# Routing part of the tokens inside the attentions instead of after them

## What was changed

The first stage of routing is split. In attention a, tiles 0 to 7 are routed in the slots 60 to 93 of a schedule that ends at slot 105: group 0 wholly, with its first 6 sends, and group 1 up to the exponent and `one_more`. In attention b, all routing in its last batch concerns tiles 0 to 11: groups 0 and 1 wholly, with 22 sends, and group 2 up to its score, spread over the 24 units of that batch. The experts stages do the rest in a new order of their own, so 58 and 42 sends remain in them. To make room, attention a's weights, `qk`, `tmp`, `xn` and `xT` lie over the buffers of the expert weights and of the routing, and the expert weights are loaded once the last tile's q and k have been turned; in attention b, routing takes over an arena of buffers that only the preparation of batches uses.

The diff, cut to its core:

```diff
+SCORED, PLACED, EARLY = 3, 2, 22
+SENT_A = 6
...
+    def __init__(self, nc, ctx, sb, xs_d, tag, arena=None):
...
+            if arena is not None:
+                return arena.take(shape, dt)
...
+        early = sb["Wgu"][:, :, :, :].rearrange("p c e n -> p (c e n)")
+        wqkv = early[:, 0:6 * D].rearrange("p (c n) -> p c n", c=2)
...
+        half = NT * ROW // 2
+        tmp = r.rows[:, :, :].rearrange("p t r -> p (t r)")[:, half:half + TJ * QK].rearrange("p (j n) -> p j n", j=TJ)
+        late = r.hot[:, :, :, :].rearrange("p t k e -> p (t k e)")[:, TJ * K * E:]
+        xn = late[:, 0:2 * D].rearrange("p (i n) -> p i n", i=2)
+        xT = late[:, 2 * D:4 * D].rearrange("p (i c n) -> p i c n", i=2, c=2)
+        xr = buf("xr", [P, 2, 2, 2, P])
+        qk = early[:, 6 * D:6 * D + TJ * QK].rearrange("p (j n) -> p j n", j=TJ)
...
+        R_STATS, R_VAR, R_STD, R_INVERT = [60, 71], [63, 74], [66, 76], [68, 78]
+        R_TURN, R_KEEP, R_LOGIT, R_EXP, R_ONE = [72, 76, 82, 84], [73, 77, 83, 85], [78, 90], [79, 91], [80, 93]
+        R_LOG, R_SOFT, R_ROOT, R_TOP, R_RANK, R_TAKE, R_POS = [81], [82], [83], [85], [88], [89], [90]
...
+            sp.wait_ge(sb["filled"], 16 * NB)
+            sp.wait_ge(qkT_psum, NT)
             sp.dma_start(sb["Wgu"][:, :, :, :], sb["gate_up_d"].rearrange("(c p) e n -> p c e n", p=P)
...
+            pool.wait_ge(sb["filled"], 16 * NB)
+            for k in range(SENT_A):
+                r.send(pool, k // (TJ * K), k % (TJ * K))
...
+            def keep_pair(k):
+
+                act.wait_ge(xr_psum, k + 1)
+                wait(act, r.lg_psum, TJ * (k // 2))
+                act.activation(xr[:, k % 2], p_xr, ACT.Copy).then_inc(xr_ready, 1)
...
+                for q in at(slot, R_STD):
+                    r.deviation(act, q)
+                for k in at(slot, R_KEEP):
+                    keep_pair(k)
+                for q in at(slot, R_EXP):
+                    r.exponent(act, q)
+                for q in at(slot, R_LOG):
+                    r.logarithm(act, q)
+                for q in at(slot, R_ROOT):
+                    r.root(act, q)
+                for q in at(slot, R_TAKE):
+                    r.take_ranks(act, q)
...
+            def turn_pair(k):
+
+                pe.wait_ge(r.xn_ready, 2 * k + 2)
+                bank_read()
+                for i in range(2):
+                    for c in range(2):
+                        mm = pe.transpose(p_xr[:, i, c, :], r.rows[:, 2 * k + i, c * P:(c + 1) * P], ident)
+                mm.then_inc(xr_psum, 1)
+                issued["xr"] += 1
+
+            def logits(q):
+
+                if q == 0:
+                    pe.wait_ge(r.in_ready, 32)
+                bank_read()
+                for j in range(TJ):
+                    r.logit(pe, TJ * q + j, xr[:, j // 2, j % 2])
+                issued["lg"] += 1
+
+            def ranks(q):
+
+                bank_read()
+                r.ranks(pe, q)
+                issued["rank"] += 1
...
+                for q in range(len(R_STATS)):
+                    if 0 <= slot - R_STATS[q] < TJ:
+                        t = TJ * q + slot - R_STATS[q]
+                        v.wait_ge(x_added, t + 1)
+                        r.tile_stats(v, t)
+                    if slot == R_VAR[q]:
+                        r.variance(v, q)
+                    if slot == R_INVERT[q]:
+                        r.invert(v, q)
+                    if 0 <= slot - R_INVERT[q] < TJ:
+                        r.standardise(v, TJ * q + slot - R_INVERT[q])
+                for q in at(slot, R_ONE):
+                    r.one_more(v, q)
+                for q in at(slot, R_SOFT):
+                    r.softplus(v, q)
+                for q in at(slot, R_TOP):
+                    v.wait_ge(r.in_ready, 32)
+                    r.top_experts(v, q)
+                for q in at(slot, R_POS):
+                    v.wait_ge(r.zeroed, 2)
+                    r.positions(v, q)
...
+        TURN_AT, KEEP_AT = [0, 0, 4, 6, 13, 15], [0, 0, 4, 7, 14, 16]
+        LOGIT_AT, EXP_AT, ONE_AT = [2, 8, 17], [3, 9, 19], [4, 10, 20]
+        LOG_AT, SOFT_AT, TOP_AT = [4, 10], [5, 11], [6, 14]
+        RANK_AT, TAKE_AT, POS_AT = [11, 16], [12, 17], [13, 18]
...
+            r.clear(pool)
+            for k in range(EARLY):
+                r.send(pool, k // (TJ * K), k % (TJ * K))
...
+            def route(u):
+
+                for q in at(u, EXP_AT[:SCORED]):
+                    r.exponent(act, q)
+                for q in at(u, LOG_AT[:PLACED]):
+                    r.logarithm(act, q)
+                for k in at(u, KEEP_AT[:2 * SCORED]):
+                    keep_pair(k)
+                for q in at(u, LOG_AT[:PLACED]):
+                    r.root(act, q)
+                for q in at(u, TAKE_AT[:PLACED]):
+                    r.take_ranks(act, q)
...
+                if not more:
+                    for q in range(SCORED):
+                        r.deviation(act, q)
+                    route(0)
...
+            def logits(q, placed):
+
+                wait(pe, r.lg_ready, 2 * q)
+                wait(pe, r.rank_ready, placed)
+                pe.wait_ge(xr_ready, 2 * q + 2)
+                for j in range(TJ):
+                    r.logit(pe, TJ * q + j, xr[:, j // 2, j % 2])
+
+            def route(u):
+
+                if u == LOGIT_AT[0]:
+                    pe.wait_ge(r.in_ready, 32)
+                for k in at(u, TURN_AT[:2 * SCORED]):
+                    turn_pair(k)
+                for q in at(u, LOGIT_AT[:SCORED]):
+                    logits(q, len([w for w in RANK_AT[:PLACED] if w < u]))
+                for q in at(u, RANK_AT[:PLACED]):
+                    wait(pe, r.lg_ready, 2 * len([w for w in LOGIT_AT[:SCORED] if w <= u]))
+                    wait(pe, r.rank_ready, q)
+                    r.ranks(pe, q)
...
                 pe.wait_ge(m_read, NMB * b + NMB)
+                if not more:
+                    route(0)
                 pe.wait_ge(max_rows, 16 * b + 16)
...
+            def norm(q):
+
+                r.invert(v, q)
+                for t in range(TJ * q, TJ * q + TJ):
+                    r.standardise(v, t)
+
+            def route(u):
+
+                for q in at(u, ONE_AT[:SCORED]):
+                    r.one_more(v, q)
+                for q in at(u, SOFT_AT[:PLACED]):
+                    r.softplus(v, q)
+                for q in at(u, TOP_AT[:PLACED]):
+                    r.top_experts(v, q)
+                for q in at(u, POS_AT[:PLACED]):
+                    r.positions(v, q)
...
+                    for q in range(SCORED):
+                        for t in range(TJ * q, TJ * q + TJ):
+                            r.tile_stats(v, t)
+                        r.variance(v, q)
+                        if q >= 1:
+                            norm(q - 1)
+                    norm(SCORED - 1)
+                    v.wait_ge(r.in_ready, 32)
+                    v.wait_ge(r.zeroed, 2)
...
+        ORDER = {None: [0, 1, 2, 3], "a": [2, 3, 0, 1], "b": [3, 0, 1, 2]}[stage]
+        SENT = {None: 0, "a": SENT_A, "b": EARLY}[stage]
...
+            for k in range(SENT, NT * K):
+                r.send(pool, k // (TJ * K), k % (TJ * K))
...
+            elif stage == "b":
+                last = NB - 1
+                r.deviation(act, last)
+                for i in range(TJ):
+                    keep_tile(act, i)
+                for q in range(PLACED, last):
+                    if q >= SCORED:
+                        r.logarithm(act, q)
+                        r.root(act, q)
+                    r.take_ranks(act, q)
+                r.exponent(act, last)
+                r.logarithm(act, last)
+                r.root(act, last)
+                for i in range(TJ, 2 * TJ):
+                    keep_tile(act, i)
+                sigmoid_shared(0)
+                r.take_ranks(act, last)
+                for b in range(1, NB):
+                    if b + 1 < NB:
+                        for i in range(TJ * (b + 1), TJ * (b + 2)):
+                            keep_tile(act, i)
+                    sigmoid_shared(b)
...
+            elif stage == "b":
+                last = NB - 1
+                for i in range(TJ):
+                    turn_tile(pe, i)
+                for q in range(PLACED, last):
+                    ranks(q, last)
+                logits(pe, last)
+                for i in range(TJ, 2 * TJ):
+                    turn_tile(pe, i)
+                shared_up(pe, 0)
+                ranks(last, NB)
+                for b in range(1, NB):
+                    if b + 1 < NB:
+                        for i in range(TJ * (b + 1), TJ * (b + 2)):
+                            turn_tile(pe, i)
+                    shared_up(pe, b)
+                    if b == 1:
+                        spread_plan()
+                    shared_down(pe, b - 1)
+                shared_down(pe, NB - 1)
...
+            if stage == "a":
+                for q in (2, 3):
```

(120 more changed lines are left out.)

288 lines of the change are left out of this document (204 added, 84 removed).

## The program it belongs to

```python
x = x + attn_a(layernorm(x))          # 4 batches of 512 tokens, 16 heads, scores**4, causal
x = x + ffn(layernorm(x))
x = x + attn_b(layernorm(x))          # softmax, causal
x = x + ffn(layernorm(x))

def ffn(flat):                        # K = 4 of E = 32 experts, I = 128
    scores = sqrt(softplus(flat @ router_w.T))
    _, idx = top_k(scores + expert_bias, K)
    topv = take_along_axis(scores, idx); topv = topv / topv.sum()
    out = sum over experts e of p[:, e] * clamped_swiglu(flat, w[e])
    return out + clamped_swiglu(flat, shared weights)
```

## Where the time went without the edit

| what | value |
|---|---|
| median of 3 runs | 1356.07 us (1354.28 to 1365.26) |
| profiled execution | 1358.45 us, span 1356.8 us |
| PE busy | 1010.7 us, 74% |
| DVE busy | 758.9 us, 56% |
| ACT busy | 578.6 us, 43% |
| POOL busy | 437.6 us, 32% |
| mean granted TensorE clock | 0.842 |
| sends of experts a, L365 | 64, 63.5 us busy, 46.7 us idle before them |
| sends of experts b, L365 | 64, 62.1 us busy, 46.6 us idle before them |

### One profiled run, no edit

One profiled execution on the slowest core, in us unless ns is written; L12 is line 12 of the kernel. 1 busy time (PEld: TensorE's weight loads), 2 busy tenths in 40 slices (PEclk: granted clock), 3 DMA queues, 4 the chain that ended last, 5 costly groups with the idle time before them and its releaser, 6 DMA issues. The chain is left out here.

```text
span 1356.8 us, 22777 instructions
## 1 busy us (share of the span) xinstructions
PE 1010.7 (74%) x6816; PEld 689.6 (51%) x6816; DVE 758.9 (56%) x2362; ACT 578.6 (43%) x1068; POOL 437.6 (32%) x469
## 2 busy tenths in 40 slices
PE   4798998996555889991669859869695455999970
PEld 2344554554332778881435625536354233788860
DVE  4656465644664466662795662733804662666547
ACT  2465565663540344441416617337163520444440
POOL 1312121310477255565201102002000674455660
PEclk8787798977567899996788979989986676999995
DMA  9999990003122434433400023000003223444428
GB/s 364 414 414 414 414 384 2 1 1 127 55 104 100 123 119 142 144 111 116 164 2 3 1 100 160 1 3 0 2 3 130 84 108 105 128 131 138 145 57 309
DMA packets 71731, 180.53 MB, mean 133 GB/s; under 512 B 12002, under 2 KB 41650, under 8 KB 70844
## 3 DMA queue, kind: packets, MB, share of 16 engines
q1 hardware_dynamic: 56264, 145.08, 29.2%
q0 software_dynamic: 15360, 34.13, 7.1%
HBM read 73.56 MB, written 113.97 MB: 138 GB/s over the span
## 5 line engine op out<-in xcount | busy, mean ns | idle before, releaser
L541 ACT ACTIVATE s_a_sb<-ps 128x1024 f32<-128x1024 f32 x96 | 84.4, 881 | 93.2 <-PE ps L714 93.2
L1744 POOL DMA_INDIRECT results<-rows_mix_a_sb,toi_mix_a_sb x96 | 94.7, 987 | 89.8 <-ACT rows_mix_a_sb L1681 71.1
L1744 POOL DMA_INDIRECT results<-rows_mix_b_sb,toi_mix_b_sb x96 | 95.4, 994 | 86.6 <-ACT rows_mix_b_sb L1681 68.0
L714 PE MATMUL ps<-qT_a_sb,kT_a_sb 32*128 32x256 f32 (+1 forms) x768 | 108.3, 405 | 9.0 <-ACT kT_a_sb L593 5.5
L1200 ACT ACTIVATE pr_b_sb<-ps 128x1024 f32<-128x1024 f32 x96 | 84.2, 882 | 64.5 <-PE ps L1323 52.6
L863 DVE TENSOR_TENSOR pr_a_sb<-s_a_sb 128x1024 f32<-128x1024 f32 x64 | 61.6, 962 | 85.6 <-POOL s_a_sb L504 78.7
L504 POOL TENSOR_SCALAR_AFFINE_SELECT s_a_sb<-s_a_sb 128x512 f32<-128x512 f32 x64 | 50.1, 783 | 167.8 <-ACT s_a_sb L541 167.5
L1460 DVE TENSOR_REDUCE nm_b_sb<-ps 128x2 f32<-128x256 f32 (+3 forms) x128 | 94.6, 816 | 1.4 <-PE ps L1298 1.1
L1634 PE MATMUL ps<-Wgu_sb,xT_mix_a_sb 128*128 x384 | 94.2, 390 | 0.0
L714 PEld LDWEIGHTS ps<-qT_a_sb,kT_a_sb 32*128 32x128 f32 x768 | 68.2, 207 | 50.3 <-issue 35.2
L1114 POOL TENSOR_TENSOR qk_b_sb<-qk_b_sb,stk_b_sb 128x512 f32<-128x512 f32 x16 | 19.0, 1185 | 230.1 <-ACT stk_b_sb L1171 230.0
(11 more groups left out here) (364 smaller groups left out, 2348.0 us busy)
## 6 DMA issues: line engine op xcount, KB each, us to landing
dispatched<-wqkv_a_sb SPq DMA_DIRECT2D x4, 16896.0 KB, 94.6
Wgu_sb<-gate_up SPq DMA_DIRECT2D x2, 8448.0 KB, 51.3
xs_mix_a_sb<-dispatched SPq DMA_DIRECT2D x96, 132.0 KB
xs_mix_b_sb<-dispatched SPq DMA_DIRECT2D x96, 132.0 KB
Wgu_sb<-results SPq DMA_DIRECT2D x8, 1024.0 KB, 13.5
Wd_mix_a_sb<-down SPq DMA_DIRECT2D x1, 4224.0 KB, 13.5
Wd_mix_b_sb<-down SPq DMA_DIRECT2D x1, 4224.0 KB
xT_all_mix_b_sb<-results SPq DMA_DIRECT2D x8, 512.0 KB, 6.6
```

The source lines that it names most:

```text
L541: act.activation(s2[:, u % 3, :, 0:w], scores[u % 2][:, :, 0:w], ACT.Square).then_inc(s_read, 1)
L714: mm = pe.matmul(scores[u % 2][:, i, 0:w], kT[r:r + 32, b % 2, chunk, i % 2, mt * P:(mt + 1) * P], qT[r:r + 32, b % 2, chunk, qc * 256 + o ...
L1744: pool.indirect_dma_start(y_d, CLS(ap=toi[:, p % RING, i:i + 1], axis=0), ys[:, p % RING, i, :], None, bounds_check=NRES - 1, oob_is_err=F ...
```

## Measured

The kernel now needs 2.8% less time.

The changed kernel takes 1320.74 us, median of 4 runs (1315.19 to 1330.64), against 1360.66 us for the kernel before in the same comparison: ratio 0.9721, 95% interval 0.9676 to 0.9767. The forecast was 1313 us, range 1285 to 1335. The profiled execution of the changed kernel took 1330.64 us, the longest of its four, so its rows show less gain (1356.8 - 1329.0 = 27.8 us of span) than the medians do.

The account below looks back on a forecast made before the run. Routing in each experts stage was taken as bound by GpSimd's sends. Savings of 51 us (experts b) and 27 (experts a), less 25 (attention b) and 10 (attention a), gave 43 us saved: 1313 us, range 1285 to 1335.

Parts of the forecast that it names:

- The main cause: Both experts stages: GpSimd's first send waits 27.4 us, 64 sends take about 81 us; about 117 us a stage.
- Experts b, 66 us forecast: Experts b to its first pair: 42 sends in 53 us, 9 us behind, 4 us of waits; 51 us saved.
- 9 us behind them: Experts b: the first pair of expert tiles runs 9 us after the sends.
- 4 us of waits for positions: Experts b: sends wait 4 us for positions of groups 2 and 3, whose arithmetic must fit ahead of them.
- Experts a, 90 us forecast: Experts a to its first pair: 58 sends, 73 us plus 9, and 8 for routing, shared expert and plan; 27 saved.
- Attention b's last batch, 25 us forecast: ScalarE paces 24 units; some ten table loads of 1.28 us, small passes and a later start add about 25 us.
- the later start forecast: Attention b's last batch: units start a little later, as rows are standardised and turned first; within the 25 us.
- Attention a, 10 us forecast: Attention a: more slack in its last slots and fewer table loads, so routing adds only about 10 us.
- The strongest rival: Routing waits stretch both attention tails by 40 us each, shared expert and plan delay pairs: 1360 us; no separate chance given.

Follow-up runs that it names:

- first half of the change: Attention a and experts a as changed, attention b and experts b as in the kernel before; 1346.81 us against 1364.68, ratio 0.9891.
- second half of the change: Attention b and experts b as changed, attention a and experts a as in the kernel before; 1343.18 us against 1366.90, ratio 0.9817.

## Looking back

### Why the prediction was right in the sum and not in every step

**The main cause, and it was forecast.** The kernel gets faster because, in both experts stages, the path ran through GpSimd's 64 sends and a wait of 27.4 us ahead of the first one, and the change starts them with the stage and hides some of them in the attention. Experts b reached its first pair in 67.8 us instead of 115.1, experts a in 86.0 instead of 116.6. With the 22 early sends of attention b put back into experts b alone, the first pair came at 89.2 us and the kernel took 1351.56 us, ratio 0.9884 instead of 0.9721. So 21 us of experts b's gain are the hidden sends and 26 the first wait. How the gain of experts a divides was not tested; its sends start 0.5 us after the set-up instead of 27.5. Only the first half of the change gave 0.9891, only the second 0.9817; the product, 0.971, is the whole.

**Experts b, 66 us forecast: 67.8.** The number held, but not its reason. It was built as 42 sends at 1.27 us, 9 us behind them and 4 us of waits for positions. There were no such waits: GpSimd issued its sends without a hole, and the last one started 54.6 us into the stage. The 9 us had been read from the edge of a window; before the change the first pair started 6.7 us after the last send. After it the pair came 13.2 us after the last send, 1 us behind the shared expert's last products on TensorE, a term that the forecast had at nothing here. So it was luck that the sum came within 2 us. In the five traces with the early sends the last send lay at 53.9 to 55.1 us, the pair always right behind the shared products: at 66.9 and 67.8 us where the stage's granted clock was 0.72, at 62.6 to 64.3 where it was 0.78 to 0.79. The sends are close behind: with the second half of the change alone (62.8 us), the chain that ended last still runs through them. The two ends lie within some 6 us of each other.

**Experts a, 90 us forecast: 86.0** in the changed kernel's trace, and 85.9 to 89.1 in five others with the same code. Here the forecast did put the shared expert and the plan on top of the sends, and that is what ended last: the sends stood once, 4.45 us, for positions, the last one started at 77.8 us, the last shared products ended at 85 us, the pair followed.

**Attention b's last batch, 25 us forecast: 33.9.** This step failed in its reason, and in size by 7 to 9 us: it said that ScalarE paces the 24 units (a block of scores and its exponent each), so that table loads and small passes on ScalarE are what is added. Before the change TensorE was busy 29.5 of the units' 30 us, ScalarE 22.6; of the 13.7 us that ScalarE stood idle before its exponents, 12.7 were a wait for scores. The units are a ring: scores of a unit wait for the exponent of the unit two before, the exponent waits for the scores. Both engines put work into it: ScalarE six of the batch's ten table loads of 1.28 us, TensorE three blocks of logits of 3.3 to 3.6 us each and the turns. With the routing's logarithm and root left out for copies, so that eight of the ten loads went, the batch took 69.1 us, with one logit matmul for a group 71.4, with both 64.2, against a mean of 80.7 over three executions of the batch as changed and 49.0 before. Neither engine is the cause alone, and the two savings overlap (16.5 us together, 20.9 added up). Of the 15 us that stay, 4 are the later start forecast (rows standardised and turned ahead of the first scores: 11.3 instead of 7.2 us), 8 the units, 3 the tail; these were not taken apart further. The runs without switches or logits are one execution each.

The granted clock belongs to that cost, a term that the forecast did not have. Over the units it was 0.91 before and 0.74 after. The first units run at 0.50, the lower of its two levels, in both kernels; before the change it then rose and stayed up, after it it fell three times. Two of these falls follow a standstill of TensorE, 2.75 and 2.96 us long, in which it waited for an exponent while ScalarE switched tables. In all four traces with the switches there are two such standstills, of 2.7 to 3.5 us, and in seven of the eight places the clock fell during or right behind them. Without the switches it stayed at the upper level from 976 to 1013 us. The three blocks of logits ran at the lower level at least in part, where they took 3.3 to 3.6 us; at the upper level a block took 1.94 in other executions. So the 11.6 us that the run without switches saves are two things, each about half, estimated from the units alone: TensorE idle 3.6 us instead of 9.0, and the same 422 matmul records in 38.4 us at a clock of 0.90 instead of 44.2 (mean of three executions at 0.74, 0.83 and 0.83). With one logit matmul the clock was already up at 0.87, which is why the two savings overlap, as far as single traces can show it.

On the tables, the Trainium skill, "ScalarE: Activation LUTs", section "Table sets: the hidden batching unit", says to batch calls by set; the run without switches shows what they cost this batch, 11.6 us with the clock's part. The Trainium skill, "ScalarE: Activation LUTs", section "What ACT_TABLE_LOAD costs", counts about 2.66 us a switch with the drain; the rows here show a load of 1.28 us starting 0.01 us behind one ACTIVATE and the next ACTIVATE 0.02 us behind it, and the measurement decides: 1.28 us was the price of a load on ScalarE itself.

**Attention a, 10 us forecast: 16.8 in the pair of traces.** This was nearer than the pair says. The same code took 337.8 to 347.5 us in six executions, mean 342.3, and the code before it 327.3 and 333.6, mean 330.4: about 12 us. The spread goes with the granted clock from 240 us to the stage's end: at 0.88 to 0.91 three executions took 337.8 to 338.5 us and the old code 327.3, at 0.79 to 0.80 three took 344.1 to 347.5 and the old code 333.6, so 11 to 13 us at like clock. What in the stage takes them was not tested.

**Not forecast:** the pairs of experts a took 190.1 us instead of 194.1 (189.9 to 191.2 in five more executions, 195.2 in one with that half as before). It is TensorE's time: the same 864 matmul records took 159.1 us instead of 163.4, at a granted clock of 0.96 instead of 0.93. Why the clock was higher was not tested.

**The sum.** 47 + 31 + 4 - 34 - 17 - 4 is 27 us by one pair of profiles. Over all executions, with 50, 29, 4 saved and 32, 12 paid, it is 39, which the medians show: 1360.66 - 1320.74 = 39.9. The 3.8 us that attention b lost ahead of its last batch is no part of it: six executions took 342.0 us there in the mean, the code before 342.4 and 343.6. Forecast were 43, and the closeness is partly luck: some 9 us that the two attentions cost more were made up in part by 4 us that nobody forecast and 2 more in experts a. The strongest rival, that both attentions' tails stretch by 40 us each while the shared expert and the plan hold the pairs back, came true to four fifths in attention b, to a third in attention a, and by some 6 us in experts b.

### What to carry to other kernels

When a serial stream of small sends ends a stage, start it in the stage before, as long as its engine idles there: here 28 sends and two waits of 27 us left the path. But work that is moved into a loop where two engines wait for each other in turn is paid on both, in good part, even where one of them shows idle time; read whose wait ends last in that loop before pricing the move, and move first what needs neither (the early sends cost the loop at most some 4 us here, table switches and logits 16.5). A standstill in such a loop can be paid twice, as the wait itself and as a lower clock behind it: here about half of what the table switches cost was the clock, by the estimate above. When the long pole is shortened, look at what comes second: here the shared expert's last products took over some 6 us behind the sends.

### What the runs showed of the hardware that was not expected

Identical code differs between executions by more than some stages gain: attention a from 337.8 to 347.5 us in six, attention b's last batch from 78.8 to 82.9 in three (of these, one without the sends). In attention a the spread goes with the granted clock, 0.88 to 0.91 against 0.79 to 0.80. Two traces are too few to price a term of 10 us; the executions of the other experiments served as repeats.

GpSimd's sends cost the same in an attention as in the experts stage before the change: 22 sends started 1.27 us apart from 1011.94 to 1038.61 us while the attention's units ran beside them, 64 sends 1.27 us apart in experts b before. The 42 left in experts b were a little slower, 1.31 us apart.

In seven of eight places where TensorE waited 2.7 to 3.5 us for a table switch, the granted clock fell to its lower level during or right behind the wait. A block of 16 matmul records of the logits took 3.46 us at that level, 1.94 at the upper one.
